# A two-layer graph network on one core: the mix in a new order, earlier reloads, four chunks built ahead

## Chip, core and metric

One NeuronCore of a Trainium2 chip runs the whole program as one launch. The metric is the device time of that launch in microseconds. TensorE multiplies, VectorE (DVE), ScalarE (ACT) and GpSimd (POOL) compute beside it, and SyncE (SP) issues the transfers of adjacency rows.

## What is computed

For each of eight batches, with `adj` of 2048 x 2048 and `x` of 2048 x 64 in float32:

```python
Ws = 0.5 * (adj + adj.T);  A = sigmoid(U @ U.T)          # U is 2048 x 16
K = Ws * A;  deg = maximum(K.sum(-1), EPS);  d = rsqrt(deg)
x1 = layernorm(x + w_scale * (K * d[:, None] * d[None, :]) @ x)
out = layernorm(x1 + adj.T @ (x1 @ weight) + bias)
```

## The kernel before

A batch's adjacency matrix is held as 16 rows of tiles, each 128 x 2048 (1 MB). Its 16 column tiles fall into four groups of four (512 columns, `CW`). Two groups make a half, called phase in the mix. Per batch there are three pieces of work.

**Build.** The lower triangle of K is written over the rows, in 40 chunks (`build_chunks`): chunk (j, g) is row j, the tiles of group g up to the diagonal. Row 0 to 3 have one chunk each, 4 to 7 two, 8 to 11 three, 12 to 15 four. For each chunk TensorE turns the blocks above the diagonal into PSUM (`build_chunk`, L392), VectorE adds them to the row (L713), TensorE makes U U^T (`gate_chunk`, L407), ACT its sigmoid (L605), VectorE multiplies (L721). Three PSUM banks hold turned blocks and three hold gates, so chunks go in groups of three: three additions, then three multiplications. POOL adds up the columns of rows 1 to 13 into `shared` (L371), which ACT has cleared first (L657, behind the second gate); TensorE adds rows 14 and 15 and sums over the partitions (L416, L421). From row and column sums VectorE makes the degrees, their root and `z` = x d (L733 to L754).

**Mix.** y = K z, with z as the stationary operand and rows as the moving one (`product`, L464): 16 rows in each of two phases, two groups of columns side by side. What lies above the diagonal is not stored; for it TensorE turns blocks of the lower triangle (`turn_k`, L447), ACT copies a full unit (512 columns) into a ring of `KT` tiles, `kt` (L635), or a part beside the diagonal into the row itself. 24 full units go in eight turns of three. The list that `mix_plan` returns sets the order for TensorE and ACT. After a phase ACT copies y out (L640), TensorE turns it (L498) and VectorE runs the first layer norm over 8 tiles (`norm0`, L777 to L786). Within the mix of batch b lie also the end of the second layer of batch b-1: the product with the weight (L524), its turn back (L531) and the second norm on VectorE (`norm1`, L811 to L820).

**Spread.** adj^T x1 needs the rows as they were. SP loads the overwritten columns anew (`load_again`, L318) after phases of the mix. A piece (m, h) multiplies row m's half h (`piece`, L512); 32 pieces are a batch. They are interleaved with the build of the next batch (`window_plan`): `LEAD` pieces first, then a group of three chunks and some pieces (`BEHIND`) in turn. When both pieces of row m are done, SP loads row m of the next batch into its place (`load_next`, L279). The first `EARLY` rows have a second place each and are loaded during the mix.

Every engine works its instructions off in order and waits for counted semaphores. Of the names in the change, `kt_used` counts used tiles of the ring, `kt_ready` turns in PSUM, `kt_done` copies of them, `y_ready` finished phases, `row_used` spread rows, `k_done` built chunks, `n1_read` the reads of `ps_o` by the second norm. Batch 0 is built alone at the start, and batch 7 has no build behind it.

Of the kernel before, what the change touches and what calls it, by code (L numbers as in the profile page):

```python
# [25 lines left out]
P = 128  # L26
CHUNK = 4
# [40 lines left out]
def mix_plan():  # L68

    def diagonals(i):
        return ("turn", [[diagonal(i), diagonal(i + 2)], [diagonal(i + 1), diagonal(i + 5)],
                         [diagonal(i + 4), diagonal(i + 6)]])

    def turn(*units):
        return ("turn", [[above(g, i)] for g, i in units])

    return [diagonals(0),  # L80
            ("rows", 0, [8, 9, 10]),
            ("weight",), turn((1, 0), (1, 1), (1, 2)), ("turn_out",),
            ("rows", 0, [11, 12, 13, 4]),
            turn((1, 3), (2, 0), (3, 0)),
            ("rows", 0, [5, 6, 7, 14]),
            turn((2, 1), (3, 1), (2, 2)),
            ("rows", 0, [0, 1, 2, 3, 15]),
            ("rows", 1, [0]),
            diagonals(8),
            ("rows", 1, [1]),  # L90
            turn((3, 2), (2, 3), (3, 3)), ("turn_y",),
            ("rows", 1, [12, 2]),
            turn((2, 4), (3, 4), (2, 5)),
            ("rows", 1, [13, 3]),
            turn((3, 5), (2, 6), (3, 6)),
            ("rows", 1, [14, 4]),
            turn((2, 7), (3, 7), (3, 8)),
            ("rows", 1, [5, 6]),
            turn((3, 9), (3, 10), (3, 11)),
            ("rows", 1, [7, 8, 9, 10, 11, 15])]  # L100


def chunk_groups(chunks):

    return [[0]] + [list(range(c, c + 3)) for c in range(1, len(chunks), 3)]


def window_plan(T, chunks):

    n = LEAD  # L110
    groups = chunk_groups(chunks)
# [9 lines left out]
def graph_layers(nc, x, adj, u, w_scale, weight, bias, out):  # L121
# [13 lines left out]
    tile_at = {(unit[1], unit[2][0] // CHUNK): n for n, unit in enumerate(fulls)}  # L135
    PHASES = G // 2
    HALF = T // PHASES
    spread_order = list(range(EARLY, T)) + list(range(EARLY))
# [3 lines left out]
    SUMMED = sum(1 for j, g, _ in chunks if 0 < j < ONES_FROM and CHUNK * g < j)  # L142
# [12 lines left out]
    def loads(row, b, t, n):  # L155

        again = row // HALF + 1
        return 16 * ((1 + again) * (b if row >= EARLY else t) + (1 if n == 1 else 1 + again))

    with ExitStack() as ctx:  # L160
# [85 lines left out]
        kt_used = sem("kt_used")  # L246
        y_ready = sem("y_ready")
# [19 lines left out]
        turn_banks = [ps_t[:, 0, :], ps_t[:, 1, :], ps_c[:, :]]  # L267
        gate_banks = [ps_a[:, 0, :], ps_a[:, 1, :], ps_v[:, :]]
# [8 lines left out]
        def _(sp):  # L277
# [7 lines left out]
            def behind_the_mix(b, t, par, spread_before=True, last=False):  # L285
# [12 lines left out]
                sp.wait_ge(y_ready, PHASES * b + 1)  # L298
                for row in range(CHUNK, HALF):
                    load_again(b, par, row, 0, HALF)  # L300
                for row in range(CHUNK):
                    load_again(b, par, row, 0, CHUNK)
                for g in (2, 3):
                    sp.wait_ge(kt_ready, NE * b + last_turned(g, HALF))
                    for row in range(CHUNK * g, CHUNK * g + CHUNK):
                        load_again(b, par, row, 0, HALF)
                sp.wait_ge(y_ready, PHASES * b + PHASES)
                for row in range(HALF, T):
                    load_again(b, par, row, HALF, CHUNK * (row // CHUNK + 1))

            def last_turned(g, before):

                return 1 + max(e for e, entry in enumerate(entries) for _, i, cols in entry
                               if i < before and cols[0] // CHUNK == g)
# [6 lines left out]
            def load_next(b, t, par, n):  # L321

                sp.wait_ge(row_used, T * b + n + 1)
                load_row(b + 1, t + par, 1 - par, spread_order[n])

            def behind_the_spread(b, t, par, spread_before=True):
                for n in range(T - EARLY):
# [24 lines left out]
        def _(pool):  # L352
# [5 lines left out]
            def column_sums(b, par):  # L358
# [3 lines left out]
                n = 0  # L362
                for c, (j, g, blocks) in enumerate(chunks):
                    w = P * len([i for i in blocks if i < j])
                    if j >= ONES_FROM or not w:
                        continue
                    pool.wait_ge(k_done, NCH * b + c + 1)
                    if n:
                        pool.wait_ge(acc_step, base + n)
                    acc = shared[:, g * CW:g * CW + w]  # L370
                    pool.tensor_tensor(acc, acc, rows[:, place(j, par), g * CW:g * CW + w], ALU.add).then_inc(acc_step, 1)  # L371
                    n += 1
# [8 lines left out]
        def _(pe):  # L381
            def build_chunk(b, t, par, c):
# [3 lines left out]
                bank = turn_banks[c % 3]  # L386
                if first_of_row[j] == c:
                    pe.wait_ge(adj_in[place(j, par)], loads(j, b, t, 1))
                if c >= 3:
                    pe.wait_ge(sum_done, NCH * b + c - 2)  # L390
                for k, i in enumerate(blocks):
                    last = pe.transpose(bank[:, k * P:(k + 1) * P],  # L392
# [3 lines left out]
            def gate_chunk(b, c):  # L396
# [3 lines left out]
                if c >= 3:  # L400
                    pe.wait_ge(k_done, NCH * b + c - 2)
                elif b > 0:
                    if c < 2:
# [3 lines left out]
                pe.matmul(gate_banks[c % 3][:, 0:w], u_left[:, j * P:(j + 1) * P], u_right[:, g * CW:g * CW + w],  # L407
# [44 lines left out]
            def product(b, par, phase, i, first):  # L452
# [450 lines left out]
```

## Time and profile before

| | us |
|---|---|
| three runs: 935.0, 935.17, 935.2, median | 935.17 |
| the profiled execution | 937.61 |
| its span, first to last instruction | 935.8 |
| TensorE busy | 857.8 (92%) |
| VectorE busy | 584.0 (62%) |
| ACT busy | 328.6 (35%) |
| POOL busy | 240.4 (26%) |

The mean granted clock of TensorE was 0.978 of its full speed. The DMA engines were busy for two thirds of the span (65.9%), with 227.59 MB. A busy TensorE is not TensorE at its peak: its instructions overlap, and their ends are modelled. The starts of instructions that follow one another are therefore used as prices below, not their lengths.

### The profile page before, as it was taken

The page shows a single profiled execution, that of the slowest core. Times are in us where ns is not written, and L with a number is a line of the kernel's source. Part 1 is how long each engine was busy: PE and PEld are TensorE (multiplying, and loading weights), DVE is VectorE, ACT ScalarE, POOL GpSimd, SP SyncE. Part 2 cuts the span into 40 slices and gives each one's busy share as a digit, 9 for nine tenths or more (in the row PEclk, how much of TensorE's full clock was granted, in tenths as well). Part 3 has the DMA queues.
Part 4 walks back from the last instruction along what each step waited for, and adds up shares of the span by engine and source line. Part 5 has one row for each costly group of instructions (what it writes and reads, how often), then busy time and mean ns, then how long its engine had stood idle before and what let it go on. Part 6 is the DMA issues. An engine that isn't in the chain of part 4 may idle for free.

```text
span 935.8 us, 13580 instructions
## 1 busy us (share of the span) xinstructions
PE 857.8 (92%) x4794; PEld 415.2 (44%) x4832; DVE 584.0 (62%) x1633; ACT 328.6 (35%) x678; POOL 240.4 (26%) x230
## 2 busy tenths in 40 slices
PE   4669989999899989999899998999989998999994
PEld 3434435443444534545354543545345453454531
DVE  4970379653795348853697437965379644886325
ACT  4433234341443423334243433433244341433400
POOL 1830038000570006500183003800057000750000
PEclk8999999999999999999999999999999999999997
DMA  8942797459954698457983679645895459840751
GB/s 342 404 184 70 284 414 242 175 164 339 368 170 180 181 399 303 152 193 243 410 299 96 227 281 419 241 160 197 310 381 186 180 171 386 323 155 8 236 229 23
DMA packets 79780, 227.59 MB, mean 243 GB/s; under 512 B 38624, under 2 KB 38752, under 8 KB 63328
## 3 DMA queue, kind: packets, MB, share of 16 engines
q1 hardware_dynamic: 79264, 226.65, 65.9%
q8 instruction: 39, 0.64, 0.3%
q14 instruction: 29, 0.24, 0.1%
q10 hardware_dynamic: 448, 0.07, 0.0%
HBM read 222.50 MB, written 4.19 MB: 242 GB/s over the span
## 4 chain that ended last, share of the span: by engine, by line
PE 72%; DMA 17%; DVE 8%; issue 2%; SPq 1%; DVEq 0%
PE ps_a L464 25%; DMA rows<-in_adj 17%; PE ps_o L512 17%; PE ps_t L447 9%; PE ps_t L392 6%; PE ps_c L447 4%; PE ps_a L407 2%; PE ps_c L392 2%; PE ps_v L407 2%; PE ps_o L524 2%; PE ps_c L421 1%; DVE rows L721 1%; PE ps_v L498 1%; PE ps_c L416 1%; DVE rows L713 1%
## 5 line engine op out<-in xcount | busy, mean ns | idle before, releaser
L371 POOL TENSOR_TENSOR shared<-shared,rows 128x512 f32<-128x512 f32 (+2 forms) x224 | 239.7, 1070 | 592.1 <-ACT shared L657 512.1
L512 PE MATMUL ps_o<-rows,xs 128*64 128x512 f32 x1024 | 251.6, 614 | 16.5 <-DVE xs L786 15.5
L605 ACT ACTIVATE ps_a<-ps_a 128x512 f32<-128x512 f32 (+3 forms) x216 | 115.1, 533 | 282.4 <-PE ps_a L407 219.6
L464 PE MATMUL ps_a<-rows,shared 128*64 128x512 f32 x640 | 179.5, 604 | 2.9 <-DVE shared L754 2.9
L713 DVE TENSOR_TENSOR rows<-rows,ps_t 128x512 f32<-128x512 f32 (+3 forms) x216 | 133.6, 618 | 37.4 <-PE ps_t L392 36.1
L392 PE MATMUL ps_t<-ident,rows 128*128 128x128 f32 x760 | 128.5, 288 | 27.3 <-DMA rows<-in_adj 22.7
L392 PEld LDWEIGHTS ps_t<-ident,rows 128*128 128x128 f32 x760 | 86.0, 144 | 120.5 <-DVE rows L713 43.2
L721 DVE SCALAR_TENSOR_TENSOR rows<-rows,ps_a 128x512 f32<-128x512 f32 (+3 forms) x216 | 133.4, 617 | 3.5 <-ACT ps_a L605 1.1
L777 DVE TENSOR_TENSOR square<-ps_v,d_out 128x512 f32<-128x512 f32 x16 | 11.1, 691 | 189.9 <-PE ps_v L498 189.9
L512 PEld LDWEIGHTS ps_o<-rows,xs 128*64 128x64 f32 x1024 | 63.9, 137 | 134.6 <-issue 117.5
L447 PEld LDWEIGHTS ps_t<-ident,rows 128*128 128x128 f32 x640 | 69.1, 141 | 63.1 <-issue 56.6
L635 ACT COPY kt_more<-ps_t 128x512 f32<-128x512 f32 x96 | 52.4, 589 | 121.4 <-PE ps_t L447 121.4
L464 PE MATMUL ps_a<-kt_more,shared 128*64 128x512 f32 x288 | 93.1, 601 | 0.0
L464 PEld LDWEIGHTS ps_a<-rows,shared 128*64 128x64 f32 x640 | 50.3, 137 | 93.8 <-issue 83.8
L447 PE MATMUL ps_t<-ident,rows 128*128 128x128 f32 x640 | 87.0, 279 | 0.0
L407 PE MATMUL ps_a<-u_right,u_left 128*128 128x512 bf16 (+3 forms) x178 | 61.9, 358 | 5.9 <-DVE rows L721 5.8
L721 DVE SCALAR_TENSOR_TENSOR rows<-rows,ps_v 128x512 f32<-128x512 f32 (+3 forms) x104 | 59.3, 570 | 11.5 <-ACT ps_v L605 11.5
L713 DVE TENSOR_TENSOR rows<-rows,ps_c 128x512 f32<-128x512 f32 (+3 forms) x104 | 59.0, 567 | 0.4 <-PE ps_c L392 0.2
L392 PE MATMUL ps_c<-ident,rows 128*128 128x128 f32 x328 | 54.3, 278 | 0.4 <-DMA rows<-in_adj 0.4
L605 ACT ACTIVATE ps_v<-ps_v 128x512 f32<-128x512 f32 (+3 forms) x104 | 50.8, 489 | 6.0 <-PE ps_v L407 6.0
L447 PE MATMUL ps_c<-ident,rows 128*128 128x128 f32 x320 | 48.0, 273 | 0.0
L796 DVE TENSOR_TENSOR xs<-xs,ps_o 128x512 f32<-128x512 f32 x16 | 11.0, 687 | 58.6 <-PE ps_o L531 58.4
(90 smaller groups left out, 697.7 us busy)
## 6 DMA issues: line engine op xcount, KB each, us to landing
rows<-in_adj SPq DMA_DIRECT2D x128, 1024.0 KB, 10.4
rows<-in_adj SPq DMA_DIRECT2D x128, 512.0 KB, 7.8
rows<-in_adj SPq DMA_DIRECT2D x64, 256.0 KB, 7.5
xs<-in_x SPq DMA_DIRECT2D x8, 512.0 KB, 6.9
out<-xs SPq DMA_DIRECT2D x7, 512.0 KB, 3.8
out<-xs SPq DMA_DIRECT2D x2, 256.0 KB, 2.6
rows<-in_L_gnn_U SPq DMA_DIRECT2D x1, 128.0 KB, 2.1
weight<-in_L_gnn_weight ACTq DMA_DIRECT2D x2, 16.0 KB, 4.6
```

The lines of the kernel that those rows point to most:

```text
L371: pool.tensor_tensor(acc, acc, rows[:, place(j, par), g * CW:g * CW + w], ALU.add).then_inc(acc_step, 1)
L392: last = pe.transpose(bank[:, k * P:(k + 1) * P], rows[:, place(i, par), j * P:(j + 1) * P], ident[:, :])
L407: pe.matmul(gate_banks[c % 3][:, 0:w], u_left[:, j * P:(j + 1) * P], u_right[:, g * CW:g * CW + w], start=True, stop=True).then_inc(gate_r ...
L447: last = pe.transpose(turn_banks[e % 3][:, lane * P:(lane + 1) * P], rows[:, place(j, par), i * P:(i + 1) * P], ident[:, :])
L464: last = pe.matmul(ps_a[C * half:C * half + C, phase, :], z[:, i], moving, start=first, stop=True, skip_group_check=True)
L512: last = pe.matmul(ps_o[C * q:C * q + C, h, :], xs[:, par, m, :], rows[:, place(m, par), g * CW:(g + 1) * CW], start=(m == spread_order[0] ...
L524: pe.matmul(ps_o[:, h, :], weight2[:, :], ut[:, h, :], start=True, stop=True, skip_group_check=True).then_inc(o_ready, 1)
L605: act.activation(gate_banks[c % 3][:, 0:w], gate_banks[c % 3][:, 0:w], ACT.Sigmoid).then_inc(gate_done, 1)
L635: act.copy(to, turn_banks[e % 3][:, lane:lane + w]).then_inc(kt_done, 1)
L713: dve.tensor_tensor(k, k, turn_banks[c % 3][:, 0:w], ALU.add).then_inc(sum_done, 1)
L721: dve.scalar_tensor_tensor(k, k, 1.0, gate_banks[c % 3][:, 0:w], ALU.mult, ALU.mult, accum_out=row_sums[:, j, g:g + 1]).then_inc(k_done, 1)
L777: link(dve.tensor_tensor(part.rearrange("p (h k) c -> p h k c", h=2), y, dv, ALU.mult))
```

## The change

- The order of the mix (`mix_plan`) is new: the rows of tiles 8 to 15 come first in phase 0, and rows 0 to 7 of phase 1 are taken among them; the turns of groups 2 and 3 for rows 0 to 7 come first. The first full turn stands ahead of the first rows, and so ahead of the wait for z.
- Steps named `free` say after which step SP may reload which columns of which rows: rows 8 to 15 (left half) after the sixth full turn, rows 0 to 7 after phase 0, rows 12 to 15 (right half) after rows 13 and 14 of phase 1. Only rows 8 to 11, columns 8 to 12, are reloaded behind the mix. A new semaphore, `slot_done`, counts products that read a row's own columns.
- `EARLY` 4 becomes 6, `KT` 8 becomes 6, and `yt` shares the place of `ut`. ACT takes the spread out of PSUM behind the first six diagonal copies instead of ahead of them.
- Chunks 0 to 3 of the next batch are built within the mix, each behind a turn, in the two banks of `ps_o`. The first piece of the spread waits for them.
- The spread begins with rows 6, 7, 4, 5, 0; `LEAD` 8 becomes 10; twelve groups of three chunks stay in the window, with 21 pieces among them instead of 20 among fourteen groups; one piece instead of four is left behind the close of the build.
- POOL sums up to 1024 columns in one instruction instead of 512.

```diff
-EARLY = 4
-LEAD = 8
-BEHIND = (2, 2, 1, 2, 1, 2, 1, 2, 1, 1, 2, 1, 1, 1)
+EARLY = 6
+LEAD = 10
+SPREAD = (6, 7, 4, 5, 0, 8, 9, 10, 11, 12, 13, 14, 15, 1, 2, 3)
+BEHIND = (3, 2, 2, 2, 2, 2, 2, 1, 2, 1, 1, 1)
+SPAN = 2 * CHUNK
+FIRST = 4
-KT = 8
-Z_ORDER = (2, 3, 1, 0)
+KT = 6
+Z_ORDER = (2, 0, 3, 1)
...
-    return [diagonals(0),
+    return [diagonals(0), ("spread_out",), turn((2, 0), (3, 0), (2, 1)),
             ("rows", 0, [8, 9, 10]),
-            ("weight",), turn((1, 0), (1, 1), (1, 2)), ("turn_out",),
...
+            ("weight",), turn((3, 1), (2, 2), (3, 2)), ("turn_out",),
+            ("rows", 0, [11, 12, 4]),
+            turn((2, 3), (3, 3), (2, 4)),
+            ("rows", 1, [0, 1]), ("rows", 0, [13]),
+            turn((3, 4), (2, 5), (3, 5)), ("chunk", 0),
+            ("rows", 1, [2, 3]),
+            turn((2, 6), (3, 6), (2, 7)), ("chunk", 1),
+            ("rows", 1, [4]), ("rows", 0, [14, 15]),
+            turn((3, 7), (1, 0), (1, 1)), ("free", range(8, 16), 0, 8), ("chunk", 2),
+            ("rows", 1, [5, 6, 7]),
+            turn((1, 2), (1, 3), (3, 8)), ("chunk", 3),
+            ("rows", 0, [0, 1, 5, 6, 7, 2, 3]), ("leave", 0),
+            ("free", [4, 5, 6, 7], 0, 8), ("free", [0, 1, 2, 3], 0, 4),
+            diagonals(8), ("turn_y",), ("norm", 0),
+            ("rows", 1, [15, 8, 12]),
             turn((3, 9), (3, 10), (3, 11)),
-            ("rows", 1, [7, 8, 9, 10, 11, 15])]
+            ("rows", 1, [13, 14]), ("free", [12, 13, 14, 15], 8, 16),
+            ("rows", 1, [9, 10, 11]), ("leave", 1), ("norm", 1)]
+
+def window_loads():
+    return [("free", [8, 9, 10, 11], 8, 12)]
...
-        yt = sb("yt", [P, 2, CW])
+        yt = ut
...
+        turn_banks = [ps_t[:, 0, :], ps_t[:, 1, :], ps_c[:, :], ps_o[:, 0, :]]
+        gate_banks = [ps_a[:, 0, :], ps_a[:, 1, :], ps_v[:, :], ps_o[:, 1, :]]
+        def since(b, c):
+            return c if b == 0 else c - FIRST
+        def bank(b, c):
+            return since(b, c) % 3 if since(b, c) >= 0 else 3
...
+                    elif step[0] == "free":
+                        sp.wait_ge(kt_ready, NE * b + turned)
+                        sp.wait_ge(slot_done, NS * b + read)
+                        if ended == 1:
+                            sp.wait_ge(y_ready, PHASES * b + ended)
+                        for row in step[1]:
+                            load_again(b, par, row, step[2], step[3])
...
+                for n, (j, lo, hi) in enumerate(spans):
+                    pool.wait_ge(k_done, NCH * b + first_of_row[j] + (hi - 1) // CHUNK + 1)
...
+                    acc = shared[:, lo * P:hi * P]
+                    pool.tensor_tensor(acc, acc, rows[:, place(j, par), lo * P:hi * P], ALU.add).then_inc(acc_step, 1)
...
-                if c >= 3:
+                if since(b, c) >= 3:
                     pe.wait_ge(k_done, NCH * b + c - 2)
+                elif since(b, c) < 0:
+                    if c > 0:
+                        pe.wait_ge(k_done, NCH * b + c)
...
+                    elif step[0] == "chunk" and b < B - 1:
+                        build_chunk(b + 1, (b + 1) // 2, 1 - par, step[1])
+                        gate_chunk(b + 1, step[1])
...
-                if n == 0 and b > 0:
+                if n == 0 and b < B - 1:
+                    pe.wait_ge(k_done, NCH * (b + 1) + FIRST)
+                elif n == 0:
                     pe.wait_ge(n1_read, 2 * b)
...
+                for step in plan_of_mix:
+                    if step[0] == "chunk" and b < B - 1:
+                        add(b + 1, 1 - par, step[1])
+                        multiply(b + 1, 1 - par, step[1])
+                    elif step[0] == "norm":
+                        norm0(b, par, step[1])
```

## Rows read from the trace of the kernel before

**Rows 1.** The page's fourth part: the chain that ended last, shares by engine.

```profile
PE 72%; DMA 17%; DVE 8%; issue 2%; SPq 1%; DVEq 0%
```

**Rows 2.** Stretches: start:end, length, busy PE, PEld, DVE, ACT, POOL, clock, DMA, GB/s.

```profile
451.00:459.00 8.00, 5.79 (x33) 2.44 (x30) 5.67 (x22) 0.26 (x1) 0.00 (x0) 1.00 1.04 419
...
483.00:491.00 8.00, 8.00 (x53) 4.61 (x51) 7.92 (x25) 2.96 (x7) 7.14 (x7) 1.00 0.75 250
```

**Rows 3.** Timeline, marks of batches: start us, length us, engine, line, operation, out<-in.

```profile
60.95 0.22 DVE L733 TENSOR_REDUCE row_sum<-row_sums 128x16 f32<-128x64 f32 x1
66.78 3.69 PE L464 MATMUL ps_a<-rows,shared 128*64 128x512 f32 x10 [2.86 <-DVE shared L754]
...
394.11 0.22 DVE L733 TENSOR_REDUCE row_sum<-row_sums 128x16 f32<-128x64 f32 x1
400.50 1.03 PE L464 MATMUL ps_a<-rows,shared 128*64 128x512 f32 x4
...
445.53 1.89 PE L512 MATMUL ps_o<-rows,xs 128*64 128x512 f32 x8
...
505.01 0.22 DVE L733 TENSOR_REDUCE row_sum<-row_sums 128x16 f32<-128x64 f32 x1
...
839.22 0.22 DVE L733 TENSOR_REDUCE row_sum<-row_sums 128x16 f32<-128x64 f32 x1
```

**Rows 4.** Waits, 449 to 506 us: who <- for whom: us, times, longest us.

```profile
PE ps_t L392 <- DMA rows<-in_adj: 3.3, 4, 1.7
PE ps_o L512 <- DVE xs L786: 2.2, 1, 2.2
...
DVE rows L713 <- PE ps_t L392: 4.0, 5, 1.7
DVE rows L721 <- ACT ps_v L605: 1.6, 1, 1.6
```

**Rows 5.** Timeline of VectorE in the window: first instructions of groups of chunks.

```profile
455.81 0.29 DVE L713 TENSOR_TENSOR rows<-rows,ps_t 128x128 f32<-128x128 f32 x1
...
488.15 0.68 DVE L713 TENSOR_TENSOR rows<-rows,ps_t 128x512 f32<-128x512 f32 x1
...
490.97 0.68 DVE L713 TENSOR_TENSOR rows<-rows,ps_t 128x512 f32<-128x512 f32 x1
...
494.59 0.42 DVE L713 TENSOR_TENSOR rows<-rows,ps_t 128x256 f32<-128x256 f32 x1
```

**Rows 6.** Timeline of the mix: a turn and the next rows; the last of norm1.

```profile
410.85 1.09 PE L447 MATMUL ps_t<-ident,rows 128*128 128x128 f32 x8
...
412.31 3.65 PE L464 MATMUL ps_a<-rows,shared 128*64 128x512 f32 x16
...
417.46 1.22 DVE L820 TENSOR_TENSOR xs<-xs,n_inv 128x1024 f32<-128x1024 f32 x1
```

**Rows 7.** Timeline of TensorE in the window: starts of chunk groups and pieces.

```profile
483.84 0.66 PE L392 MATMUL ps_t<-ident,rows 128*128 128x128 f32 x4
...
485.94 1.08 PE L512 MATMUL ps_o<-rows,xs 128*64 128x512 f32 x4
486.95 0.66 PE L392 MATMUL ps_t<-ident,rows 128*128 128x128 f32 x4
...
491.69 1.94 PE L512 MATMUL ps_o<-rows,xs 128*64 128x512 f32 x8
493.56 0.44 PE L392 MATMUL ps_t<-ident,rows 128*128 128x128 f32 x2
```

**Rows 8.** Groups by line and form: count | busy us, mean ns | idle before.

```profile
L635 ACT COPY kt_more<-ps_t 128x512 f32<-128x512 f32 x96 | 52.4, 589 | 121.4 <-PE ps_t L447 121.4
...
L371 POOL TENSOR_TENSOR shared<-shared,rows 128x512 f32<-128x512 f32 x144 | 183.7, 1275 | 48.7 <-DVE rows L721 30.2 <-POOL shared L371 0.9
```

**Rows 9.** DMA issues, 460 to 470 and 478 to 494 us: count, KB, median to landing.

```profile
rows<-in_adj SPq DMA_DIRECT2D x2, 1024.0 KB, 10.0
...
rows<-in_adj SPq DMA_DIRECT2D x3, 1024.0 KB, 5.2
```

More of the change, by code:

```diff
@@ L141, in graph_layers @@
     ONES_FROM = T - BY_ONES
-    SUMMED = sum(1 for j, g, _ in chunks if 0 < j < ONES_FROM and CHUNK * g < j)
+    spans = [(j, lo, min(lo + SPAN, j)) for j in range(1, ONES_FROM) for lo in range(0, j, SPAN)]
+    SUMMED = len(spans)
     first_of_row = {}
@@ L297, in behind_the_mix @@
                     store(b - 1, 1 - par)
[L298 to L306, printed above, removed]
-                sp.wait_ge(y_ready, PHASES * b + PHASES)
[L308 to L314, printed above, removed]
+                turned, read, ended = 0, 0, 0
+                for step in plan_of_mix:
+                    if step[0] == "turn":
+                        turned += len(step[1])
+                    elif step[0] == "rows":
+                        read += sum((i, 2 * step[1]) not in tile_at or (i, 2 * step[1] + 1) not in tile_at for i in step[2])
+                    elif step[0] == "leave":
+                        read, ended = read - 1, ended + 1
+                    elif step[0] == "free":
[5 more added lines that the diff above has]
+                            load_again(b, par, row, step[2], step[3])
+                sp.wait_ge(y_ready, PHASES * b + PHASES)
+                for step in loads_behind:
+                    if step[0] == "free":
+                        for row in step[1]:
+                            load_again(b, par, row, step[2], step[3])
+                    elif not last:
+                        load_next(b, t, par, step[1])
             def load_again(b, par, row, lo, hi):
@@ L450, in turn_k, with product @@
                 last.then_inc(kt_ready, 1)
-            def product(b, par, phase, i, first):
-                if phase == 0:
-                    pe.wait_ge(z_ready, G * b + Z_ORDER.index(i // CHUNK) + 1)
-                for half in range(2):
+            def product(b, par, phase, i, first, last):
+                if phase == 0 or first:
+                    pe.wait_ge(z_ready, G * b + G if phase else G * b + Z_ORDER.index(i // CHUNK) + 1)
+                halves = sorted(range(2), key=lambda half: (i, 2 * phase + half) not in tile_at)
+                for half in halves:
                     g = 2 * phase + half
@@ L650, in mix_batch, with build @@
                             leave_out(b - 1, h)
-                    elif step[0] == "rows" and step[1] != left:
-                        leave(left)
-                        left = step[1]
-                leave(left)
+                    elif step[0] == "chunk" and b < B - 1:
+                        gate(b + 1, step[1])
+                    elif step[0] == "leave":
+                        leave(step[1])
             def clear_sums():
                 act.copy(shared[:, :], zero[:, :].to_broadcast([P, N])).then_inc(sums_zero, 1)
-            def build(b, spread=True):
-                gates(b, spread)
+            def build(b):
+                for c in range(FIRST if b else 0, NCH):
+                    gate(b, c)
+                    if b and since(b, c) == CLEAR_AT:
+                        clear_sums()
                 degrees(b)
@@ L827, in mix_batch @@
                     norm1(b - 1, 1 - par, slice(0, T))
[L828 to L829 removed]
+                for step in plan_of_mix:
+                    if step[0] == "chunk" and b < B - 1:
[3 more added lines that the diff above has]
+                        norm0(b, par, step[1])
             dve.memset(weight2[:, :], 0.0).then_inc(weight_zero, 1)
```

145 lines of the change are left out of this document (62 added, 83 removed).

## The prediction

> **What bounds the kernel now.** I read the chain of waits on the page first: most of it is TensorE, but 17% is loads of adjacency rows [rows 1]. The stretches of one batch show where: from 451 to 459 us the DMA engines are full and TensorE is busy for only 5.79 of 8 us, from 483 to 491 us VectorE is busy for 7.92 of 8 [rows 2]. So I cut a batch at three marks of the timeline [rows 3]: E, where the first piece of the spread ends the mix (445.53), D, where VectorE has built the last chunk of the next batch (505.01, L733), and Z, the first product of the next mix. E to D is the window, 59.48 us; D to Z takes 6.39 (394.11 to 400.50), Z to E, the mix, 45.03. From the first D to the last are 778.27 us in seven periods, 111.18 each; less 6.39 and 45.03 the mean window is 59.76.
>
> In the mix TensorE's instructions follow one another without a gap, as the stretch priced below shows, so it is priced by instructions. The window is different. Its waits [rows 4] are 3.3 us of TensorE for rows, 2.2 for the second half's norm, 4.0 of VectorE for turned blocks and 1.6 for a sigmoid that stands behind the clearing of the sums. VectorE's work is priced by its starts [rows 5]: norm0 of the second half leaves it at 455.81, E + 10.28; three full chunks take 494.59 - 490.97 = 3.62, 1.21 each; two full ones and one of a single block take 2.82, so one block costs 0.41, and by interpolation two cost 0.67 and three 0.94. Of the forty chunks of a batch 28 are full and four each have one, two and three blocks: 33.9 + 8.1 = 42.0. Then 10.28 + 42.0 + 4.0 + 1.6 = 57.9 of 59.5: **the window is VectorE's chain with the rows' waits in it**, and 1.6 us remain for small waits.
>
> **The change, part by part.**
>
> *Four chunks go to the mix.* Rows 0 to 3 (10 of 136 blocks) leave the window: VectorE loses 0.41 + 0.67 + 0.94 + 1.21 = 3.23 us there, so 38.8 stay. In the mix VectorE has finished norm1 at 417.46 + 1.22 = 418.68, Z + 18.18 [rows 6], and is idle until norm0, which covers them. TensorE has no cover in the mix: its turn of 12 blocks costs 412.31 - 410.85 = 1.46 [rows 6], 0.122 a block; three full chunks with their gates take 485.94 - 483.84 = 2.10 [rows 7], so gates are 0.64 per 12 blocks. Ten blocks cost 1.22 + 0.53, and four switches of some 0.06 make it 2.0 per mix, 14.0 in seven.
>
> *Waits that this adds to TensorE's queue.* Chunk 1 waits for chunk 0's product on VectorE, which stands behind norm1; behind that wait stand all later turns and products. By the same prices (rows 0.86 each, 0.15 a switch) TensorE comes there at Z + 18.9; VectorE needs two short instructions after Z + 18.18, ready at about 18.8. I take nothing; a norm1 later by 1 us would cost 1 us a batch. The later chunks have a run of three rows and a turn (4.1 us) between them.
>
> *Ring of six instead of eight.* The second and third copy of a turn may wait for a product that TensorE issues right behind that turn, and the next turn needs the copies, since it writes the same three PSUM banks. A copy takes 0.589 [rows 8]: one row and two copies end 0.86 + 1.18 = 2.04 behind the turn. At least two rows (1.87) lie between two turns, and the third bank is written 0.97 behind the first: 2.84. Nothing, with a rival below.
>
> *First turn ahead of Z.* Three units now stand between the close of the build and the first product. In batch 0, where no piece stands there, D to Z takes 66.78 - 60.95 = 5.83 [rows 3]: the chain over the column sums and the root. In the others four pieces fill it to 6.39. Afterwards one piece and the turn (1.01 + 1.46) stand there instead of four pieces (3.58); the chain rules, 0.56 less in seven batches, 3.9. The turn is gone from all eight mixes: 11.7. So the mixes together grow by 14.0 - 11.7 = 2.3. ACT takes the spread's two copies behind the six diagonal ones instead of ahead: at 0.589 each all eight are done by D + 6.7 if they begin at D + 2.0, and the weight's product wants them three rows after Z, D + 8.4. Nothing.
>
> *Reloads earlier, six rows double.* Rows 8 to 15 get their left halves after the sixth full turn (about Z + 24 by the prices above), rows 0 to 7 after phase 0 (Z + 35), rows 12 to 15 their right part near the end. SP waits there in order; what stands behind are later reloads and the new rows 6 and 7, whose places come free only after E. At 419 GB/s [rows 2] the 4.2 MB take 10 us, the 3.1 MB 7.4, so the queue is nearly empty at E: 1 MB and part of 2 MB remain where 3 MB stood ahead of the new rows. Rows 0 to 5 lie ready, which serve the four built chunks and the window's first four. The 3.3 us of waits for rows go as they stand.
>
> *Ten pieces ahead instead of eight, on rows whose phase 0 norm is done.* TensorE's wait of 2.2 goes: ten pieces, two switches and the turn of y take E + 9.4 and the first three chunks 1.6 more, while norm0 is done at E + 10.28.
>
> *What is late next.* A piece costs 0.86 (two in 493.56 - 491.69 = 1.87, one in 486.95 - 485.94 = 1.01, so 0.15 a switch) [rows 7]. TensorE from E: 9.4, then 126 blocks at 2.10 per 12 = 22.0, 21 pieces = 18.1, twelve switches = 1.8: 51.3, its last three chunks beginning at 51.3 - 1.0 - 2.1 = 48.2. VectorE can end 0.45 + 3.62 behind that: D = E + 52.3. VectorE alone would be through at 10.28 + 38.8 + 1.6 = 50.7 (the clearing of the sums stays). So TensorE takes the place of VectorE, by 1.6.
>
> *The row supply.* Row 8 of the next batch is loaded when piece 11 is done, E + 12.85, and chunk 12 wants it at E + 9.4 + 4.3 + 3.45 + 1.0 = 18.1: 5.3 us. The same count gives 5.1 to 5.5 for rows 9 to 12, over 7 for rows 13 to 15. A row that stands alone in the queue takes 5.2 from issue to landing, one in a full queue 10.0 [rows 9]. I take the first, since the queue is empty by E + 10, with 0.2 to issue: a wait of about 0.2 at rows 8, 10 and 12 (rows 9 and 11 profit from the wait before), 0.7 in all. D = E + 53.0.
>
> By the Trainium skill ("DMA: Bandwidth & Descriptors", section "Anatomy of one DMA — SWDGE (gpsimd) path") a transfer costs 2.0 us and its bytes at 436 GB/s, for those that GpSimd issues; for 1 MiB that is an estimate of 4.4 us. By that rule no row would be late and the sum would be 5 us lower; the trace's 5.2 speaks against it.
>
> *POOL in 1024-wide steps.* Two instructions of 1275 ns [rows 8] become one of at most 2.55 us: total work no more than now. It starts once the sums are cleared (about E + 13.5), and TensorE wants the sums at E + 50. Its 91 blocks at 0.32 are 29 us, so it ends by E + 47 where row 13 comes last. Nothing; a POOL 5 us later would cost 2.
>
> **Sum.** Windows 7 x (59.76 - 53.0) = 47.3; mixes +2.3; D to Z -3.9: 48.9 less. Batch 0's build and the tail behind the last E are as before. The profiled execution's 937.61 (span 935.8, 1.8 around it) becomes 888.7; the median, 935.17, lies 2.4 lower: 886.3. I say 887.
>
> **Rivals.** (1) *VectorE bounds the window*, if TensorE's switches overlap better: D = E + 50.7, 16 us less: 870. For it: VectorE is full late in the window now. Against: my prices come from that stretch. 0.13. (2) *The rows come late*: each loaded row takes 6.3, between 5.2 and the full queue's 10.0. Rows 8, 10 and 12 then cost 3 x (6.3 - 5.0) = 3.9 a window instead of 0.7: 887 + 7 x 3.2 = 909. For it: the slack is hardly larger than the landing. 0.17. (3) *Slower by the same supply*: at a landing of 7.6 the three waits (7.8) eat a batch's whole gain of 7.0; at 8.5 they cost 10.5 and the kernel takes 887 + 7 x 9.8 = 956. That needs reloads still in the queue when rows 8 to 12 are asked for; by the count above they have left it. 0.03. (4) *The ring stalls the mix*: if each of the seven turns waits for two copies (1.18), a batch grows by 8.3: 887 + 58 = 945. Against: the product that frees a place stands in TensorE's queue right behind the turn. 0.03. (5) *It doesn't do what it says*: the reloads are earlier, but the window's rows come as late as now. Only the four chunks leave VectorE's chain: 935.2 - 7 x 3.2 + 2.3 - 3.9 = 911. Against: rows 4 and 5 no longer wait for any piece. 0.04.
>
> **Numbers.** Forecast 887, chance 0.60 with its own 877 to 897. The range of 870 to 909 takes in rivals 1 and 2. Faster by over 0.2% (about what a measurement of this kernel can tell from no change): the forecast and rivals 1, 2 and 5, 0.60 + 0.13 + 0.17 + 0.04 = 0.94. Rivals 3 and 4 leave 0.05 slower and, near the point from which they decide, 0.01 within it.
>
> **What would show it.** Right: no wait of TensorE on the norm's x at the start of the window; E to D near 53 us; VectorE no longer full late in the window but waiting for turned blocks; a mix near 45.6 with no wait at the four chunks; D to Z of 5.8. Wrong: waits on rows 8, 10 and 12 of over 1 us each; turns of the mix that wait for ACT's copies; the sums' matmul waiting for POOL.

## The result, and the profile after

The changed kernel takes 900.3 us (median of 4 runs, 896.7 to 906.8) where the kernel before takes 935.2 on the same chip: a ratio of 0.9625 (95% interval 0.9593 to 0.9656), 3.7% faster. The forecast was 887, 13 us lower; the time lies inside the range of 870 to 909. Of the four runs the profiled one is the fastest, 896.71 us (span 894.8), so it stands 3.6 below its median, while the profiled run of before stood 2.4 above its own. Only the profiled run has a trace, so what makes the others longer is not shown. One run of the changed kernel below, 910.3, was in a slower state and stands outside every spread and ratio that is given.

The chain of waits (the page's fourth part, shares by engine) of the changed kernel answers to [rows 1]:

```profile
PE 84%; DMA 7%; DVE 6%; issue 2%; SPq 1%; DVEq 0%
```

TensorE's share is 84% instead of 72%, the loads' 7% instead of 17%. The kernel became TensorE's, as the forecast had it, but not all of the loads' part went.

The marks D, Z, E and D of one batch, from the timeline (start, length, engine, line, operation), answer to [rows 3]:

```profile
272.17 0.22 DVE L772 TENSOR_REDUCE row_sum<-row_sums 128x16 f32<-128x64 f32 x1
278.00 0.65 PE L498 MATMUL ps_a<-rows,shared 128*64 128x512 f32 x2 [0.40 <-DVE shared L793]
323.21 0.60 PE L551 MATMUL ps_o<-rows,xs 128*64 128x512 f32 x2
378.38 0.22 DVE L772 TENSOR_REDUCE row_sum<-row_sums 128x16 f32<-128x64 f32 x1
```

D to Z is 5.83, the mix 45.21, the window 55.17. All seven windows, first to last: 57.82, 53.97, 55.17, 54.30, 53.92, 54.82 and 54.85, mean 54.98. So the windows vary by 3.9 us, while D to Z is 5.83 in every batch and the mix 45.20 to 45.21 in batches 1 to 6 (42.48 in batch 0, 43.48 in batch 7). Set against the forecast, in the two profiled executions:

| term | forecast | measured |
|---|---|---|
| seven windows | -47.3 | -35.1 (mean 59.99 to 54.98) |
| eight mixes | +2.3 | -1.9 |
| D to Z, seven | -3.9 | -4.1 |
| sum | -48.9 | -41.1 (the executions: 937.61 - 896.71 = 40.9) |

The forecast's 59.76 for the mean window before took batch 0's mix and D to Z as long as the others' (they are 43.77 and 5.82); the mean of the seven was 59.99. The whole miss, and more, is in the windows. Three groups of lines show what is in one. First the waits of the window 323.2 to 378.4 (who, for whom: us, times, longest), which answer to [rows 4]:

```profile
DVE rows L751 <- PE ps_t L422: 2.6, 6, 0.6
PEld ps_c L422 <- DMA rows<-in_adj: 1.7, 2, 1.4
DVE rows L759 <- ACT ps_v L643: 1.4, 1, 1.4
PE ps_c L422 <- DMA rows<-in_adj: 1.2, 1, 1.2
DVE rows L751 <- PE ps_c L422: 1.0, 1, 1.0
```

TensorE's wait on the norm's x (2.2 before) is gone. What is left for it are rows: a matmul at L422 waits 1.2 us for row 8, the first row after the six that have a second place and the two that follow. Over the seven windows this wait is 2.4, 0 to 0.5, 1.2, 0.4, 0.2, 0.8 and 0.9: the long windows are those with the long waits.

Second, stretches of the changed kernel (start:end, length, busy PE, PEld, DVE, ACT, POOL, clock, DMA share, GB/s). The last two answer to [rows 2]: they lie 5.5 and 37.5 us behind their E, as those did.

```profile
126.00:130.00 4.00, 1.69 (x12) 0.86 (x8) 2.08 (x6) 0.00 (x0) 3.71 (x3) 1.00 0.86 307
130.00:134.00 4.00, 3.87 (x13) 1.49 (x15) 2.60 (x7) 1.56 (x3) 1.06 (x2) 0.57 0.05 18
134.00:138.00 4.00, 4.00 (x26) 1.76 (x22) 2.44 (x8) 1.24 (x3) 1.66 (x2) 1.00 0.71 252
...
282.00:290.00 8.00, 8.00 (x52) 4.73 (x52) 5.23 (x7) 2.53 (x5) 0.00 (x0) 1.00 1.01 427
...
306.00:326.00 20.00, 20.00 (x108) 8.56 (x108) 8.61 (x24) 5.77 (x14) 0.00 (x0) 1.00 1.00 357
310.00:314.00 4.00, 4.00 (x25) 1.93 (x22) 0.00 (x0) 1.07 (x3) 0.00 (x0) 1.00 1.03 420
314.00:316.00 2.00, 2.00 (x13) 1.00 (x13) 1.17 (x2) 1.24 (x5) 0.00 (x0) 1.00 1.00 270
...
328.70:336.70 8.00, 8.00 (x44) 3.12 (x40) 6.54 (x23) 2.61 (x4) 0.00 (x0) 1.00 1.02 411
360.70:368.70 8.00, 8.00 (x51) 4.55 (x50) 7.73 (x24) 2.80 (x6) 7.43 (x5) 1.00 0.86 287
```

The stretch at the window's start, 5.79 busy of 8 in [rows 2], is full now. In the first window (126 to 134) TensorE stood for 2.44 us and the clock granted over the next 4 us is 0.57: busy nearly all the time, it does 13 matmuls there, and 26 in the 4 us after those, at 1.00. The line of 306 to 326 is what I put the waits down to: over 20 us, up to and behind E at 323.21, the DMA engines are full but move 357 GB/s, where the whole rows of 1 MB at 282 to 290 come at 427. The 357 is a mean of unlike parts: from 310 to 314, where reloads of 512 KB alone move, it is 420, and from 314 to 316, with reloads of the same size, 270.

Third, the landings (DMA issues of 322 to 327, 327 to 331 and 336 to 341 us: count, KB each, median us from issue to landing), which answer to [rows 9]:

```profile
rows<-in_adj SPq DMA_DIRECT2D x4, 256.0 KB, 8.4
rows<-in_adj SPq DMA_DIRECT2D x1, 1024.0 KB, 10.2
...
rows<-in_adj SPq DMA_DIRECT2D x1, 1024.0 KB, 11.0
...
rows<-in_adj SPq DMA_DIRECT2D x2, 1024.0 KB, 5.9
```

Rows 6 and 7 are asked for right behind E and land 10.2 and 11.0 us later, behind reloads. Row 8, asked for at E + 13, is one of the two in the last line.

### The profile page after: what moved, and what is told of

Its sections match the earlier page's. It is cut to its first block, busy times and chain, and to the rows that moved or that the text cites. A ratio compares the mean times of both kernels' runs of the same rounds, so it can differ in the third digit from the quotient of the medians.

```text
span 894.8 us, 13528 instructions
## 1 busy us (share of the span) xinstructions
PE 846.4 (95%) x4832; PEld 414.3 (46%) x4832; DVE 588.0 (66%) x1633; ACT 329.4 (37%) x678; POOL 225.8 (25%) x150
## 4 chain that ended last, share of the span: by engine, by line
PE 84%; DMA 7%; DVE 6%; issue 2%; SPq 1%; DVEq 0%
PE ps_a L498 26%; PE ps_o L551 23%; PE ps_t L480 8%; DMA rows<-in_adj 7%; PE ps_t L422 7%; PE ps_c L422 4%; PE ps_a L440 3%; PE ps_c L480 3%; PE ps_v L440 2%; PE ps_o L563 2%; PE ps_c L454 2%; DVE rows L759 1%; PE ps_c L449 1%; PE ps_v L535 1%; PE ps_o L422 1%
## 5 line engine op out<-in xcount | busy, mean ns | idle before, releaser
L398 POOL TENSOR_TENSOR shared<-shared,rows 128x128 f32<-128x128 f32 (+3 forms) x144 | 225.1, 1563 | 567.4 <-ACT shared L696 493.6
L643 ACT ACTIVATE ps_a<-ps_a 128x512 f32<-128x512 f32 (+3 forms) x195 | 93.8, 519 | 256.1 <-PE ps_a L440 256.1
L751 DVE TENSOR_TENSOR rows<-rows,ps_t 128x512 f32<-128x512 f32 (+3 forms) x195 | 111.8, 607 | 24.5 <-PE ps_t L422 24.2
L759 DVE SCALAR_TENSOR_TENSOR rows<-rows,ps_a 128x512 f32<-128x512 f32 (+3 forms) x195 | 112.0, 606 | 2.0 <-ACT ps_a L643 0.8
L422 PEld LDWEIGHTS ps_t<-ident,rows 128*128 128x128 f32 x669 | 73.0, 143 | 82.1 <-issue 57.4
L422 PE MATMUL ps_t<-ident,rows 128*128 128x128 f32 x669 | 98.0, 284 | 8.7 <-DMA rows<-in_adj 4.3
L480 PE MATMUL ps_t<-ident,rows 128*128 128x128 f32 x640 | 87.0, 279 | 0.0
L759 DVE SCALAR_TENSOR_TENSOR rows<-rows,ps_v 128x512 f32<-128x512 f32 (+2 forms) x97 | 61.0, 629 | 9.6 <-ACT ps_v L643 9.6
L751 DVE TENSOR_TENSOR rows<-rows,ps_c 128x512 f32<-128x512 f32 (+2 forms) x97 | 60.9, 627 | 4.8 <-PE ps_c L422 4.7
L672 ACT COPY kt_more<-ps_t 128x512 f32<-128x512 f32 x64 | 36.0, 590 | 70.4 <-PE ps_t L480 44.1
L422 PE MATMUL ps_c<-ident,rows 128*128 128x128 f32 x349 | 55.4, 277 | 6.0 <-DMA rows<-in_adj 5.9
L643 ACT ACTIVATE ps_v<-ps_v 128x512 f32<-128x512 f32 (+2 forms) x97 | 53.2, 548 | 5.9 <-PE ps_v L440 5.9
L672 ACT COPY shared<-ps_t 128x512 f32<-128x512 f32 x64 | 34.5, 595 | 50.1 <-PE ps_a L498 42.2
```

What stands on the lines that cost most here:

```text
L398: pool.tensor_tensor(acc, acc, rows[:, place(j, par), lo * P:hi * P], ALU.add).then_inc(acc_step, 1)
L422: last = pe.transpose(into[:, k * P:(k + 1) * P], rows[:, place(i, par), j * P:(j + 1) * P], ident[:, :])
L480: last = pe.transpose(turn_banks[e % 3][:, lane * P:(lane + 1) * P], rows[:, place(j, par), i * P:(i + 1) * P], ident[:, :])
L643: act.activation(gate_banks[bank(b, c)][:, 0:w], gate_banks[bank(b, c)][:, 0:w], ACT.Sigmoid).then_inc(gate_done, 1)
L672: act.copy(to, turn_banks[e % 3][:, lane:lane + w]).then_inc(kt_done, 1)
L751: dve.tensor_tensor(k, k, turn_banks[bank(b, c)][:, 0:w], ALU.add).then_inc(sum_done, 1)
```

## The experiments

Two theories stood at the start. **A**: the window's excess over the forecast is the reload queue. It is not empty when rows 6, 7 and 8 are asked for, row 8 is late, and TensorE stands (and once loses its clock). **B**: it is the balance of TensorE and VectorE over the window, and the waits on rows are only where it shows.

**The changed kernel as it is**, on the chip of the next three (the kernel before took 937.5 there).

> The changed kernel again, unaltered, as the measure for the runs beside it. Theory A (the reloads still in the queue at the end of the mix make rows 6 and 7, and so row 8, land late; TensorE then waits 0.2 to 2.4 us at row 8's first chunk, and after the longest wait its clock falls): the runs spread by 1% again, 896 to 907, since that wait differs from run to run, and the windows differ by just these waits. Theory B (the window is long because TensorE has too many pieces in its first seven groups of chunks and VectorE is full in the last five): every window costs the same 54 to 55 us, and the spread has another cause.

896.71 us median, 894.6 to 898.6 but for the run named above; ratio 0.9566 (0.9538 to 0.9594). The spread of 1% that A expected is not seen. In its profile the windows are 53.72 to 55.55, mean 54.85, and the first one did not lose its clock. The windows go by their waits for row 8, as A has it: the longest, 55.55, has the longest (1.8), and the one of 53.72 has none on TensorE's matmuls.

**The wait for a row moved from TensorE to VectorE.**

```diff
-                if first_of_row[j] == c:
+                if j in blocks:
                     pe.wait_ge(adj_in[place(j, par)], loads(j, b, t, 1))
...
+                if first_of_row[j] == c:
+                    dve.wait_ge(adj_in[place(j, par)], loads(j, b, b // 2, 1))
                 dve.wait_ge(flip_ready, NCH * b + c + 1)
```

To build a chunk of row j TensorE turns blocks of rows up to j; row j itself is needed by the diagonal block alone, and by VectorE, which adds onto it.

> TensorE no longer waits for a row at its first chunk but at the one with the diagonal block, the only one whose blocks it reads from that row; VectorE waits for the row instead, ahead of the addition. Row 8 may land some 1.2 to 2 us later without TensorE standing still. Theory A: windows of 53.7 us, 7 to 9 us less than the unaltered kernel in the profiled run, and a smaller spread. Theory B: no more than 2 us less.

886.51 us, 886.48 to 887.06 in all runs; ratio 0.946 (0.9435 to 0.9485). The windows are 53.60 to 53.73 but for one of 54.15, mean 53.70. Its window 317.88 to 371.61 in two stretches, and the one wait for a row in it:

```profile
317.88:354.60 36.72, 36.72 (x203) 16.75 (x200) 29.77 (x83) 12.03 (x23) 18.35 (x13) 1.00 0.88 319
354.60:371.61 17.01, 16.82 (x108) 8.61 (x108) 16.67 (x46) 7.17 (x15) 9.79 (x6) 1.00 0.49 151
```

```profile
DVE rows L753 <- DMA rows<-in_adj: 0.8, 1, 0.8
```

The row is still late, by 0.8 us on VectorE, which has time there (29.77 busy of 36.72); TensorE no longer stands for a row. 10.2 us went; in the two profiles 7 x (54.85 - 53.70) = 8.1 of that is in the windows. A is confirmed for this part, and this version is 1.1% faster than the change itself. Its runs also lie closer together, but the next version, which does not wait for row 8 either, spreads by 4.6 us, so the wait is not shown to make the spread.

**Without the last two reloads.** This version leaves out 3 MB of loads and so computes something else: the spread reads rows 12 to 15 in their right half, and rows 8 to 11 in one quarter, as the build and the mix left them.

```diff
-            ("rows", 1, [13, 14]), ("free", [12, 13, 14, 15], 8, 16),
+            ("rows", 1, [13, 14]),
...
-    return [("free", [8, 9, 10, 11], 8, 12)]
+    return []
```

> Leaves out the last two reloads of a mix (right half of rows 12 to 15, columns 8 to 12 of rows 8 to 11; 3 MB), so the spread reads built values there and the output is not the reference's. The queue is empty some 8 us sooner. Theory A: rows 6 and 7 land in 5 to 7 us instead of 10 to 12, row 8 in about 5, its wait is 0.3 or less in every window and the clock doesn't fall: 8 to 9 us less than the unaltered kernel, and runs within 0.3%. Theory B: 2 us less at most.

887.94 us (887.0 to 891.6, a wider spread than A's 0.3%), ratio 0.9478 (0.9451 to 0.9505); windows 53.53 to 53.77, as without the row's wait on TensorE. The landings of the rows asked for from 318.6 to 321.1 (E is 318.56) and from 328.6 to 332.6, and a stretch from E on:

```profile
rows<-in_adj SPq DMA_DIRECT2D x1, 1024.0 KB, 6.2
...
rows<-in_adj SPq DMA_DIRECT2D x1, 1024.0 KB, 4.7
```

```profile
318.56:322.56 4.00, 4.00 (x22) 1.48 (x20) 1.38 (x2) 0.59 (x1) 0.00 (x0) 1.00 0.31 75
```

The queue is nearly empty behind E (share 0.31), row 6 lands in 6.2 us, row 8 in 4.7, and row 8 is hardly waited for (0.2 us in one window, none in the others). Two ways of taking the wait from TensorE, one without touching the queue and one by emptying it, give the same window, to 0.1 us, and the same time within their intervals. So what the rows cost the changed kernel is some 9 to 10 us, and A holds; but 53.6 instead of 52.3 stays when rows cost nothing, which is B's part.

**The first reload split**, so that the first quarter of 5 of its 8 rows is asked for after the third full turn instead of the sixth; the store goes behind it.

```diff
-            turn((2, 3), (3, 3), (2, 4)),
+            turn((2, 3), (3, 3), (2, 4)), ("free", [8, 9, 10, 11, 12], 0, 4), ("store",),
...
-            turn((3, 7), (1, 0), (1, 1)), ("free", range(8, 16), 0, 8), ("chunk", 2),
+            turn((3, 7), (1, 0), (1, 1)), ("free", [8, 9, 10, 11, 12], 4, 8),
+            ("free", [13, 14, 15], 0, 8), ("chunk", 2),
```

> The first reload is split: columns 0 to 4 of rows 8 to 12 (1.3 MB) go as soon as the third full turn is done, about 12 us earlier, into a stretch where the queue is nearly idle; the store of the batch before goes behind them. All else is as in the changed kernel. Theory A: the queue ends 3 us sooner, row 8's wait is 0.3 or less but for batch 0, 5 to 8 us less than the unaltered kernel. Theory B: no change, within 2 us.

897.09 us, ratio 0.9562 (0.9534 to 0.959): no change from the 896.71 beside it. Two stretches of it:

```profile
307.90:311.90 4.00, 4.00 (x26) 1.99 (x23) 0.00 (x0) 1.12 (x4) 0.00 (x0) 1.00 0.35 137
315.06:332.06 17.00, 17.00 (x90) 7.07 (x88) 12.47 (x38) 2.27 (x5) 0.00 (x0) 1.00 1.03 392
```

The bytes did move forward: from 307.9 to 311.9 the queue now has a gap (0.35) that it did not have. But E is 321.06, and from E - 6 to E + 11 it is as full as ever. What stands in it at E are the reloads that cannot be asked for before phase 0 and phase 1 are through: 3.1 MB at about Z + 35, 2.1 MB late in the mix, 1.0 MB at E. Earlier bytes ahead of those only open a gap in front of them. The expectation from A failed, and A is the narrower for it: it is the late reloads, not the sum of all of them.

The next five are built on the version with the row's wait on VectorE, whose windows are alike to 0.1 us but for one, so that one term at a time can be read. They ran on two other chips, where the kernel before took 934.9 and 935.2 us against 937.5 on that of the runs above; a time set beside 886.51 can be off by as much as the chips are, and the terms are therefore read from the traces.

**The four chunks back in the window.**

```diff
-FIRST = 4
+FIRST = 0
...
-            turn((3, 4), (2, 5), (3, 5)), ("chunk", 0),
+            turn((3, 4), (2, 5), (3, 5)),
```

The other three chunks go likewise; the window's first group is a chunk alone, with pieces behind 14 groups, as before the change. The first piece waits for the second norm's reads of `ps_o` instead of the mix's chunks, and TensorE waits for x again (0.5 us).

> The changed kernel with the row's wait on VectorE (as in e2, 886.5 us, window 53.6, mix 45.21), and the four chunks of rows 0 to 3 taken back out of the mix into the window, with 22 groups and pieces placed for that as before the change. If TensorE sets the window's end, the four chunks cost it there what they cost in the mix (10 blocks with gates, 1.75 to 2.0 us): window 55.4 to 55.6, mix 43.2 to 43.5, total within 3 us of 886.5. If VectorE sets the window's end, it gets its 3.2 us for these chunks back there: window 56.8, mix 43.4, so 7 x (3.2 - 1.8) = 10 us more, 896.

907.76 us, ratio 0.9707 (0.9686 to 0.9729): 21 us slower. The mix is 43.49, the window 58.39. Waits of VectorE in one window:

```profile
DVE rows L751 <- PE ps_t L422: 3.5, 6, 1.7
...
DVE rows L759 <- ACT ps_v L641: 1.6, 1, 1.6
```

And the last 10.39 us of that window, up to D:

```profile
370.26:380.65 10.39, 8.78 (x59) 4.31 (x61) 10.36 (x30) 4.37 (x9) 3.92 (x2) 1.00 0.00 0
```

The mix gives back 1.72, as expected (2.0 was the forecast's price). The window grows by 4.8, more than either theory's 1.9 or 3.2. VectorE sets its end: it is full up to D (10.36 of 10.39) where TensorE has time (8.78). It gets its 3.2 us of chunks back, and 1.6 are left over, which I put down to more waits; the longest, 1.7, stands where the first group, of a single block, is followed by two pieces on TensorE before the next blocks are turned. So the four chunks in the mix are worth 7 x (4.8 - 1.7) = 21 us, the largest single part of the gain, with the pieces placed as they are here; another placing in the window was not tried.

**The first turn behind Z.**

```diff
-            ("spread_out",), turn((2, 0), (3, 0), (2, 1)),
-            ("rows", 0, [8, 9, 10]),
+            ("spread_out",),
+            ("rows", 0, [8, 9, 10]), turn((2, 0), (3, 0), (2, 1)),
```

> The changed kernel with the row's wait on VectorE (as in e2, 886.5 us), and only the first turn of the mix put back behind its first three rows. By the prediction's step the turn lies for nothing in the chain from D to Z and costs 1.46 us in a mix: D to Z stays 5.83, each of the eight mixes grows by 1.46 (46.7 instead of 45.21), the total by 11.7: 898.2. If TensorE had time to spare in the mix, or if D to Z shrinks without the turn, the total stays within 3 us of 886.5.

898.86 us, ratio 0.961 (0.9589 to 0.9631): 12 us slower. D to Z is 5.82 to 5.83, the mix 46.47 in batches 1 to 6 (+1.26), 43.92 in batch 0 (+1.44) and 44.74 in batch 7 (+1.25), 10.3 us in all; the other 2 are not placed. The turn lies for nothing in the chain from D to Z, at 1.25 to 1.44 a batch, where the forecast's step had 1.46.

**Four rows with a second place instead of six.**

```diff
-EARLY = 6
+EARLY = 4
```

> The changed kernel with the row's wait on VectorE (as in e2, 886.5 us, window 53.6), and only four rows (0 to 3) with a second place instead of six. Rows 4 and 5 are then asked for after E and land behind the reloads still in the queue, 10 to 12 us later (as rows 6 and 7 do now), while VectorE wants row 4 at E + 10.3. If the second place of rows 4 and 5 is what carries the window's start: VectorE waits 3 to 6 us there in each window, window 56.6 to 60, total 907 to 931. If the window has that much slack in its supply: within 5 us of 886.5.

961.17 us, ratio 1.0281 (1.0256 to 1.0307): 75 us slower than with six, and slower than the kernel before. The start of one window (E is 340.45), and the waits in it:

```profile
340.45:350.50 10.05, 10.05 (x50) 3.48 (x46) 6.82 (x20) 0.59 (x1) 0.00 (x0) 1.00 1.03 380
350.50:358.90 8.40, 0.03 (x1) 0.00 (x0) 0.21 (x1) 0.00 (x0) 0.00 (x0) 0.75 0.97 407
358.90:364.40 5.50, 5.24 (x15) 2.37 (x18) 2.99 (x8) 3.04 (x4) 0.90 (x2) 0.50 0.07 31
```

```profile
DVE rows L753 <- DMA rows<-in_adj: 10.9, 4, 8.3
...
PE ps_t L422 <- DMA rows<-in_adj: 8.4, 1, 8.4
```

I expected 3 to 6 us a window; it is 11.4 (65.09). The wait itself is 8.4, with the DMA engines full all the while (shares of 1.03 and 0.97), as if the rows stood behind the late reloads, and the work behind it runs at a granted clock of 0.50 for 5.5 us. This is the rival "slower by the same supply" in kind, but at the window's first group instead of at rows 8 to 12. The two added second places keep the kernel from it.

**One piece moved behind the last group of chunks.**

```diff
-BEHIND = (3, 2, 2, 2, 2, 2, 2, 1, 2, 1, 1, 1)
+BEHIND = (3, 2, 2, 2, 2, 1, 2, 1, 2, 1, 1, 2)
```

> The changed kernel with the row's wait on VectorE (as in e2, 886.5 us, window 53.6, TensorE without a gap up to the last gates and VectorE without a gap over the last five groups), and one piece moved from behind the sixth group of chunks to behind the last one, where TensorE waits for VectorE anyway. If the coupling (VectorE's full stretch at the end begins when TensorE has turned the blocks of the eighth group) sets D, all groups behind the sixth come 0.86 us sooner, D moves by 0.5 to 0.9, D to Z stays 5.83, and the total falls by 4 to 6 us to 880.5 to 882.5. If the piece moved only trades places with the column sums behind the last group, D to Z grows by 0.9 and the total stays at 886.5.

885.59 us, ratio 0.9478 (0.9454 to 0.9502): not to be told from 886.51. The reason is in the marks: the window falls in most batches from 53.60 to 52.74, by just a piece's 0.86, but D to Z rises from 5.83 to 6.43. Behind D, TensorE of the two versions (first the one with the row's wait moved, D 371.61; then this one, D 370.20):

```profile
370.75 1.92 PE L454 MATMUL ps_c<-rows,ones 128*32 128x512 f32 x16
372.60 1.09 PE L480 MATMUL ps_t<-ident,rows 128*128 128x128 f32 x8
...
377.43 1.08 PE L498 MATMUL ps_a<-rows,shared 128*64 128x512 f32 x4 [0.40 <-DVE shared L795]
```

```profile
369.97 1.89 PE L454 MATMUL ps_c<-rows,ones 128*32 128x512 f32 x16
371.80 1.09 PE L480 MATMUL ps_t<-ident,rows 128*128 128x128 f32 x8
...
376.63 0.65 PE L498 MATMUL ps_a<-rows,shared 128*64 128x512 f32 x2 [0.40 <-DVE shared L795]
```

The column sums end 1.06 us behind D in the first (370.75 + 1.92), 1.66 in the second (369.97 + 1.89): they stand behind the piece. Both expectations were half right. D came sooner by what TensorE no longer does ahead of it, which agrees with B's part being the order in the window; but TensorE has little time left anywhere: the period goes from 104.63 to 104.37 us, and a better place for a piece is worth 0.26.

**POOL's adds back to 512 elements.**

```diff
-SPAN = 2 * CHUNK
+SPAN = CHUNK
```

> The changed kernel with the row's wait on VectorE (as in e2, 886.5 us, window 53.6, D to Z 5.83), and POOL's adds put back from 1024 to 512 elements. By the prediction's step POOL has minutes of cover: it starts when the sums are cleared and is wanted at the window's end, so the total stays within 1 us of 886.5 and D to Z at 5.83. If POOL's shorter instructions end later (more of them, each with its own start), the first matmul of the column sums waits for POOL, D to Z grows, and the total rises by over 2 us.

887.01 us, ratio 0.9484 (0.9462 to 0.9505): no change, and D to Z stays 5.82 to 5.84. The 1024-wide adds are worth nothing here, as priced.

**The kernel before, with the row's wait moved to VectorE** (the same edit as above).

> The kernel before (935.2 us, window 59.8), with one thing only changed: as in e2, TensorE waits for a new row at its diagonal block alone and VectorE waits for it ahead of its first add. If the place of the wait alone is worth what it was worth in the changed kernel, the waits of TensorE on rows (3.3 us a window) go and the total falls by up to 23 us, to 912. If VectorE's own chain and the late rows set the window before, VectorE then waits for the same rows itself: the window falls by less than 1 us, total 928 to 935.

925.32 us, ratio 0.9893 (0.9875 to 0.9912): 9.9 us, between the two expectations, neither of which was right. Four of its windows are 58.13 to 58.22, against 58.86 to 61.01 before. The place of one wait was worth 1.1% already before the change. With that wait moved in both kernels the change has a ratio of 0.946 / 0.9893 = 0.956; as it stands it had 0.9625 and 0.9566 in its two comparisons. So the rows' waits are no new cost of the change: what this edit takes away was there before, about as large, and the change did not remove it as it was forecast to.

## Why the prediction was right and where it was wrong

**What bounds the kernel.** That the window was VectorE's chain with the rows' waits in it, and becomes TensorE's, holds in the main: the chain of waits says so, TensorE is busy for 53.54 of 53.73 us in the window without TensorE's row waits, and with the four chunks back in the window VectorE sets its end again. One sign of it failed: VectorE was to be waiting for turned blocks late in the window, and is full there (7.73 of 8 us from 360.7). So the end of the window is still VectorE's.

**D to Z.** Forecast 5.83, measured 5.82 to 5.84; the turn lies in it for nothing.

**The mix.** No wait was added, as the step on TensorE's queue and the one on the ring said. The whole mix of the changed kernel in one line:

```profile
278.00:323.21 45.21, 45.21 (x254) 22.31 (x256) 22.94 (x57) 16.72 (x36) 0.00 (x0) 1.00 0.83 309
```

TensorE is busy for all of its 45.21 us, so neither chunk 1 nor a turn waits: rival 4 (945) is out. The sum of the mixes was mis-sized: -1.9 instead of +2.3. Two of its terms are measured: the chunks cost 1.72 a mix and not 2.0 (1.47 in batch 0), the turn saves 1.26 and not 1.46 (1.44 in batch 0). Together these make 11.8 - 10.3 = +1.5. Of the remaining 3.4 us, 1.3 lie in batch 0, where TensorE of the kernel before began its mix at a lower clock: 12 matmuls from 66.80 to 70.80 at a mean granted clock of 0.67, where the changed kernel does 24 from 66.85 to 70.85 at 1.00. The other 2.1, some 0.3 a batch, come with the new order of rows and turns; which of its steps they belong to was not tried and stays open. So it is in part luck that the time lies only 13 us off: the mixes gave back 4.2 of the 12.2 that the windows missed, 3.4 of them for reasons that stood in no step.

**The start of the window.** TensorE's wait on x is gone. Its first blocks of the window are turned at 327.30 in the version with the row's wait moved, 9.42 behind its E: the forecast's 9.4.

**The row supply: the step that failed.** It said that the queue is nearly empty at E and empty by E + 10, because 4.2 and 3.1 MB take 10 and 7.4 us at 419 GB/s. The bytes and the order were right, and from 306 on the queue had no gaps. The rate was not: 419 was read from 8 us of the kernel before, and these reloads go at 357 GB/s over the 20 us up to E and behind it. The 10.5 MB of a mix's reloads take 25 us at the one and 29 at the other, and the 2 MB of rows 6 and 7 stand behind them: the queue is full to about E + 13, just when row 8 is asked for. It would be natural to blame the size, 512 and 256 KB instead of 1 MB, but the trace speaks against that: reloads of 512 KB alone go at 420 from 310 to 314. By the Trainium skill ("DMA: Bandwidth & Descriptors", section "Specifications") transfers of 512 B or more can run at line rate; a reload of 512 KB over 128 partitions is 4 KB in each, one of 256 KB 2 KB. The trace agrees where the rate is 420, beside 427 for whole rows. What the step missed are the stretches between: 270 from 314 to 316 and 284 from 323 to 326. Both lie within 3 us of the time when SP asks for new reloads (from 313.0 and 323.5 on), but what slows them was not tried and stays open.

The waits came where the step did not look. It put 0.2 us on rows 8, 10 and 12 each; measured was one wait a window, for row 8, of up to 2.4, and rows 9 on, asked for once the queue was empty, land in 4.7 to 5.4 and are hardly waited for. That is the mechanism of rival 2 at one row instead of three (row 8 takes 6.5 from issue to landing in the window shown, and rival 2 had 6.3), and it explains part of what that rival would have added. The price of an undisturbed landing, 5.2, lies within what was measured. In the queue emptied by leaving out reloads row 8 takes 4.7. The estimate of 4.4 by the Trainium skill's fit for GpSimd's transfers ("DMA: Bandwidth & Descriptors", section "Anatomy of one DMA — SWDGE (gpsimd) path") is below every row landing of that version behind E.

**The granted clock** was in no step. A wait was priced at its own length. The first window, 57.82, is 4.1 longer than one without a wait for rows (53.7): 2.44 are the wait, and the other 1.7 fit the work behind it at the lower clock (13 matmuls in 4 us instead of 26). In the kernel before the mean granted clock is 0.97 in five of the seven windows and 1.00 in those of 59.48 and 60.36 us; the five are 58.86 to 61.01 long, so no price of it shows there, which agrees with VectorE setting the pace.

**What is late next: mis-sized by 1.4 us.** Without any wait for rows the forecast's D is E + 52.3; the window is 53.7 on average in the version with the row's wait moved. Its window from 317.88 shows the two parts. TensorE begins the last three chunks at 366.53, E + 48.65 instead of 48.2. VectorE begins them at 367.87, 1.34 behind that instead of 0.45, because it has been behind since 354.9: in the last five groups, which have one or two pieces each, it is full (16.67 of 17.01 us), while TensorE begins the last three of them only 2.79 and 2.96 us apart (363.57 - 360.78, 366.53 - 363.57), where VectorE needs 3.21 and 3.35. The forecast took TensorE's sum and the last group's tail, 52.3, and VectorE's sum, 50.7; here VectorE waits at the front and is full at the end, and the window takes longer than either.

So the windows' miss of 13.9 us in the profiled execution is 7 x (53.7 - 52.3) = 9.8 of coupling, and 7 x (54.98 - 53.7) = 9.0 for rows where 4.9 stood.

## What to carry to other kernels

Take a queue's rate over the stretch in question, not from its best few us: reloads of one size went at 420 and at 270 GB/s here. Price a queue by the last bytes that enter it before the one you wait for, not by the sum; bytes moved forward ahead of those only opened a gap. Put a wait on the instruction, and the engine, that needs the data itself: here one moved wait was worth 1.1% before the change and 1.1% after it. Where two engines feed each other, the stage's time can be more than the larger of the two sums, if each has its idle time at another end (53.7 here, of 51.3 and 50.7).

## What was not expected of the hardware

- Behind a wait of 2.44 us TensorE's granted clock was 0.57 on the mean of 4 us, between its levels of 1.2 and 2.4 GHz; in the other case it is 0.75 on the mean of the wait of 8.4 us and 0.50, the lower level, over the 5.5 us behind it. In all other stretches shown of the kernels after, it is 1.00.
- With all DMA engines busy (share 1.00 to 1.03) reloads of 512 KB moved 420 GB/s in one stretch and 270 in the next.
- Where TensorE set the pace, in the first mix of the kernel before, a mean granted clock of 0.67 over 4 us went with half its matmuls (12 instead of 24). In that kernel's windows, where VectorE did, those at 0.97 were no longer than those at 1.00.
